# Expert tiles of 256 rows with both weights stationary in 64-column halves

## The edit

A tile has 256 rows (TW) where it had 128, and there are 23 slots where there were 39. Both weights of an expert are copied to the fixed place and are stationary in halves of 64 columns; each half writes its own half of the partitions of the sum. The second product thus comes out turned (output columns on partitions), so that its bias is one column that VectorE adds; TensorE turns it back in two transposes and ScalarE scales it by the row's weight. Each tile has two scatters. The fillers are larger, and their memset stands later on GpSimd.

```diff
-    SLT = TOPK * T // P + E - 1
+    SLT = TOPK * T // TW + E - 1
...
-                nc.sync.dma_start(xg[i % XG][:], xs_d[bass.ds(r, P), :]).then_inc(xg_in[i % XG], 16)
+                nc.sync.dma_start(xg[i % XG][:], xs_d[bass.ds(r, TW), :].rearrange("(p s) d -> p s d", s=2)).then_inc(xg_in[i % XG], 16)
...
             for t in range(SLT):
-                pool.wait_ge(ty_out, t + 1)
-                gp.indirect_dma_start(eo_d, bass.IndirectOffsetOnAxis(xg[t % XG][:, DST:DST + 1].bitcast(U32), 0),
-                                      ysw[t % YW][:], None).then_inc(scattered[t % YW], 16)
+                for s in range(2):
+                    pool.wait_ge(ty_out, 2 * t + s + 1)
+                    gp.indirect_dma_start(eo_d, bass.IndirectOffsetOnAxis(xg[t % XG][:, s, DST:DST + 1].bitcast(U32), 0),
+                                          ysw[t % YW][:, s, :], None).then_inc(scattered[t % YW], 16)
...
-                    a.activation(tx[i % 2][:], ps[:, 7 * (i % 2), 0:P], ACT.Copy, scale=cols[:, NW:NW + 1]).then_inc(tx_out, 1)
+                    a.activation(tx[i % 2][:], ps[:, 7 * (i % 2), 0:TW], ACT.Copy, scale=cols[:, NW:NW + 1]).then_inc(tx_out, 1)
...
-                    wait(act, ty_out, t - 2)
-                    a.activation(b2w[t % 3][:], b2B[:, e[-1], :], ACT.Copy, scale=xg[t % XG][:, WT:WT + 1]).then_inc(b2w_out, 1)
...
+                if there(i - 3):
+                    t = i - 3
+                    act.wait_ge(ty_full, t + 1)
+                    if t >= YW:
+                        act.wait_ge(scattered[t % YW], 32 * (t // YW))
+                    for s in range(2):
+                        a.activation(ysw[t % YW][:, s, :], ps[:, 6, s * P:(s + 1) * P], ACT.Copy,
+                                     scale=xg[t % XG][:, s, WT:WT + 1]).then_inc(ty_out, 1)
...
-                    tr(ps[:, 7 * (i % 2), 0:P], xg[i % XG][:, 0:D], ident[:]).then_inc(tx_full, 1)
+                    for s in range(2):
+                        last = tr(ps[:, 7 * (i % 2), s * P:(s + 1) * P], xg[i % XG][:, s, 0:D], ident[:])
+                    last.then_inc(tx_full, 1)
...
-                        last = mm(ps[:, 1 + 2 * (t % 2) + j // 2, (j % 2) * P:(j % 2 + 1) * P],
-                                  w1[t % 3][:, j * P:(j + 1) * P], tx[t % 2][:], start=True, stop=True)
+                        for m in range(0, P, MH):
+                            last = mm(ps[m:m + MH, 1 + 2 * (t % 2) + j // 2, (j % 2) * TW:(j % 2 + 1) * TW],
+                                      w12[t % 3][:, j * P + m:j * P + m + MH], tx[t % 2][:], start=True, stop=True)
                         if j % 2 == 1:
                             last.then_inc(tup_full, 1)
+                if there(i - 3):
+                    t = i - 3
+                    pe.wait_ge(yT_ev, t + 1)
+                    wait(pe, ty_out, 2 * t)
+                    for s in range(2):
+                        last = tr(ps[:, 6, s * P:(s + 1) * P], yT[t % 2][:, s * P:(s + 1) * P], ident[:])
+                    last.then_inc(ty_full, 1)
                 if there(i - 2):
                     t = i - 2
-                    wait(pe, ty_out, t - 1)
+                    wait(pe, yT_ev, t)
...
-                        last = mm(ps[:, 5 + t % 2, 0:D], hT[t % 2][:, j, :], W[:, e[-2], H + j * P:H + (j + 1) * P],
-                                  start=(j == 0), stop=(j == HB - 1))
+                        for m in range(0, P, MH):
+                            last = mm(ps[m:m + MH, 5, 0:TW], w12[t % 3][:, H + j * P + m:H + j * P + m + MH], hT[t % 2][:, j, :],
+                                      start=(j == 0), stop=(j == HB - 1))
                     last.then_inc(td_full, 1)
...
-                wait(dve, tup_full, 2 * (i - 2))
-                v.tensor_copy(w1[i % 3][:], W[:, e, 0:H]).then_inc(w1_out, 1)
+                wait(dve, td_full, i - 2)
+                v.tensor_copy(w12[i % 3][:], W[:, e, :]).then_inc(w12_out, 1)
...
-                    v.scalar_tensor_tensor(out=ysw[t % YW][:], in0=ps[:, 5 + t % 2, 0:D], scalar=xg[t % XG][:, WT:WT + 1],
-                                           in1=b2w[t % 3][:], op0=ALU.mult, op1=ALU.add).then_inc(ty_out, 1)
...
+                if there(i - 2):
+                    t = i - 2
+                    dve.wait_ge(td_full, t + 1)
+                    wait(dve, ty_full, t - 1)
+                    v.tensor_scalar(yT[t % 2][:], ps[:, 5, 0:TW], bT[:, HB, bass.ds(e[-2], 1)], None, ALU.add).then_inc(yT_ev, 1)
```

More of the change, by code:

```diff
@@ L54, in xattn_moe_kernel @@
     TOPK = 2
-    R = T + P
+    TW = 2 * P
+    R = T + TW
     ROW = D + 4
@@ L58, in xattn_moe_kernel @@
     YB = 3
-    SLT = TOPK * T // P + E - 1
+    SLT = TOPK * T // TW + E - 1
     G = 6
     SLG = (SLT + 3 + G - 1) // G
-    XG = 10
+    XG = 8
     YW = 4
-    ZT = E + E
+    ZE = 2 * E
+    ZT = ZE + 2 * (E - 1)
     NCOL = HB + 3
     LAST = B - 1
+    MH = P // 2
     assert D == P and NT == 16 and NC == 4 and E == 8 and LQ == 2 * P and 2 * KD == P and T % CH == 0 and B == 8
@@ L88, in xattn_moe_kernel @@
     ot = out.rearrange("b (p s) d -> p b s d", s=2)
-    xs_d = nc.dram_tensor("sorted_scratch", (E * R + E * P, ROW), F32, kind="Internal").ap()
+    xs_d = nc.dram_tensor("sorted_scratch", (E * R + (E - 1) * TW, ROW), F32, kind="Internal").ap()
     eo_d = nc.dram_tensor("expert_out_scratch", (TOPK * T + ZT * P, D), F32, kind="Internal").ap()
@@ L144, in xattn_moe_kernel @@
         eR = sb("eR", [P, E])
-        io16 = sb("io16", [P, NT])
+        io8T = sb("io8T", [P, T // TW])
         ioT = sb("ioT", [P, SLT])
@@ L149, in xattn_moe_kernel @@
         nE = sb("nE", [P, E])
-        cmp16 = sb("cmp16", [P, E, NT])
+        cmp8T = sb("cmp8T", [P, E, T // TW])
         ntile = sb("ntile", [P, E])
@@ L192, in xattn_moe_kernel @@
         b1_s = sb("b1_s", [E, H])
-        bT = sb("bT", [P, HB, E])
+        b2_s = sb("b2_s", [E, D])
+        bT = sb("bT", [P, HB + 1, E])
         bvB = sb("bvB", [P, D])
@@ L211, in xattn_moe_kernel @@
         ph1.close()
[L212 to L218, removed]
+        xg = [sb(f"xg{i}", [P, 2, ROW]) for i in range(XG)]
+        tx = [sb(f"tx{i}", [P, TW]) for i in range(2)]
+        w12 = [sb(f"w12{i}", [P, 2 * H]) for i in range(3)]
+        hT = [sb(f"hT{i}", [P, HB, TW]) for i in range(2)]
+        yT = [sb(f"yT{i}", [P, TW]) for i in range(2)]
+        ysw = [sb(f"ysw{i}", [P, 2, D]) for i in range(YW)]
         eo = sb("eo", [P, NT, TOPK, D])
@@ L277, in xattn_moe_kernel @@
         tails, cnt_full, starts, tables = sem("tails"), sem("cnt_full"), sem("starts"), sem("tables")
-        bias_in, eo_in = sem("bias_in"), [sem(f"eo_in{c}") for c in range(NC)]
+        eo_in = [sem(f"eo_in{c}") for c in range(NC)]
         up_done, relu_out, down_done = sem("up_done"), sem("relu_out"), sem("down_done")
@@ L284, in xattn_moe_kernel @@
         tx_full, tx_out, tup_full = sem("tx_full"), sem("tx_out"), sem("tup_full")
-        w1_out = sem("w1_out")
+        w12_out = sem("w12_out")
         thA_out, thB_out, td_full = sem("thA_out"), sem("thB_out"), sem("td_full")
-        b2w_out, ty_out = sem("b2w_out"), sem("ty_out")
+        yT_ev, ty_full, ty_out = sem("yT_ev"), sem("ty_full"), sem("ty_out")
         comb_out, out_st = sem("comb_out"), sem("out_st")
@@ L344, in _ @@
             nc.sync.dma_start(b1_s[:], eb1).then_inc(rest_in, 16)
+            nc.sync.dma_start(b2_s[:], eb2).then_inc(rest_in, 16)
             nc.sync.dma_start(bvB[:], bv.partition_broadcast(P)).then_inc(rest_in, 16)
@@ L359, in _ @@
                     load_keys(craw[b % 2], b + 2, ctx_in[b % 2])
-                if b == 0:
+                if b == 3:
                     sp.wait_ge(zero_out, 1)
-                    nc.sync.dma_start(xs_d[E * R:E * R + E * P, :].rearrange("(j p) d -> p j d", p=P),
-                                      blank[:, E:ZT, :]).then_inc(zero_in, 16)
+                    nc.sync.dma_start(xs_d[E * R:E * R + (E - 1) * TW, :].rearrange("(j p) d -> p j d", p=P),
+                                      blank[:, ZE:ZT, :]).then_inc(zero_in, 16)
                 if b > 0 and b + 1 < B:
@@ L369, in _ @@
                     load_weights(2 * b + 3)
-            sp.wait_ge(pv_done, 2 * B)
-            nc.sync.dma_start(b2B[:], eb2.partition_broadcast(P)).then_inc(bias_in, 16)
             sp.wait_ge(tails, 1)
@@ L378, in _ @@
                 r = sp.value_load(taili[0:1, e:e + 1], min_val=0, max_val=E * R)
-                nc.sync.dma_start(xs_d[bass.ds(r, P), :], blank[:, e, :]).then_inc(zero_in, 16)
+                nc.sync.dma_start(xs_d[bass.ds(r, TW), :].rearrange("(p s) d -> p s d", s=2),
+                                  blank[:, 2 * e:2 * e + 2, :]).then_inc(zero_in, 16)
             sp.wait_ge(zero_in, 16 * (E + 1))
@@ L385, in _ @@
             for i in range(SLT):
-                r = sp.value_load(starti[0:1, i:i + 1], min_val=0, max_val=E * R + (E - 1) * P)
```

(65 more changed lines are left out.)

## The program it belongs to

```python
x = x + xattn(layernorm(x), ctx, ctx)
y = layernorm(x); normed = y * rsqrt(mean(y * y) + 1e-8) * norm_weight
shared = relu(normed @ sw1 + sb1) @ sw2 + sb2          # 128 -> 512 -> 128
scores, idx = top_k(sigmoid(flat @ router_w.T), 2)     # flat: normed as 2048 x 128
w = scores / (sum(scores) + 1e-6)
h = relu(einsum('td,edh->teh', flat, ew1) + eb1)       # 8 experts, 128 -> 512
eo = einsum('teh,eho->teo', h, ew2) + eb2              # 512 -> 128
x = x + shared + sum over the two chosen experts of w * eo
```

## The kernel as it stood

| | value |
|---|---|
| median of three runs | 242.76 us |
| the profiled execution's own time | 243.8 us |
| its span, first to last instruction | 242.1 us |
| PE (TensorE matmul) busy | 220.7 us, 91% |
| PEld (TensorE weight load) busy | 178.8 us, 74% |
| DVE (VectorE) busy | 165.5 us, 68% |
| ACT (ScalarE) busy | 133.0 us, 55% |
| POOL (GpSimd) busy | 115.7 us, 48% |
| mean granted TensorE clock | 0.979 |
| first expert products (L950), PE busy | 41.9 us, 312 records |
| second expert products (L962), PE busy | 41.2 us, 312 records |
| expert scatters (L536), POOL busy | 37.3 us, 39 instructions of 957 ns |

### Profiler output for the unedited kernel

How to read it: one execution, slowest core, us unless ns; L and a number is a source line. 1 busy time by engine, 2 the same in 40 slices (tenths; PEclk the granted TensorE clock), 3 DMA queues, 4 the chain that set the end, 5 groups by cost and what they waited for, 6 DMA issues and landing times.

```text
span 242.1 us, 5698 instructions
## 1 busy us (share of the span) xinstructions
PE 220.7 (91%) x1637; PEld 178.8 (74%) x1637; DVE 165.5 (68%) x574; ACT 133.0 (55%) x335; POOL 115.7 (48%) x188
## 2 busy tenths in 40 slices
PE   5988899999999999999999977999999999999930
PEld 4864566666666657556869857999999999999820
DVE  2686687979987878788766850676657676766154
ACT  2228676767474757756624322666666666666400
POOL 2626415163548584757747730244455544546300
PEclk9999999999999999999999997999999999999995
DMA  5983808172405030121031132222232222211295
GB/s 190 350 275 97 238 1 262 51 238 73 136 22 156 17 99 5 50 73 38 22 122 45 60 113 56 68 69 66 76 86 67 68 70 77 69 45 37 47 326 180
DMA packets 23712, 25.06 MB, mean 104 GB/s; under 512 B 4025, under 2 KB 18186, under 8 KB 23682
## 3 DMA queue, kind: packets, MB, share of 16 engines
q1 hardware_dynamic: 20596, 19.61, 27.4%
q0 software_dynamic: 2272, 4.72, 6.0%
q10 hardware_dynamic: 814, 0.37, 0.5%
HBM read 17.84 MB, written 6.85 MB: 102 GB/s over the span
## 4 chain that ended last, share of the span: by engine, by line
PE 74%; DVE 10%; DMA 6%; ACT 3%; issue 2%; SPq 1%; ACTq 1%; POOL 0%; POOLq 0%; DVEq 0%
PE ps L950 14%; PE ps L962 14%; PE ps L763 10%; PE ps L728 9%; PE ps L746 6%; PE ps L884 4%; DVE mx L1051 3%; PE ps L696 3%; DMA eo<-expert_out_scratch 3%; PE ps L938 2%; DVE mx L1054 2%; ACT probs L561 1%; PE ps L710 1%; DVE pT L1062 1%; DMA rows<-in_L_ffn_sb_dram 1%
## 5 line engine op out<-in xcount | busy, mean ns | idle before, releaser
L536 POOL DMA_INDIRECT expert_out_scratch<-ysw,xg x39 | 37.3, 957 | 47.8 <-DVE ysw L1257 47.5
L465 POOL DMA_INDIRECT sorted_scratch<-yr,sloti x32 | 32.2, 1007 | 23.8 <-DVE sloti L1138 16.4
L1264 DVE TENSOR_SCALAR hT<-ps,bT 128x128 f32<-128x128 f32 x78 | 23.8, 346 | 27.9 <-PE ps L950 27.7
L950 PE MATMUL ps<-tx,w 128*128 128x128 f32 x312 | 41.9, 277 | 0.3 <-DVE xa L1144 0.3
L962 PE MATMUL ps<-W,hT 128*128 x312 | 41.2, 275 | 0.0
L950 PEld LDWEIGHTS ps<-tx,w 128*128 128x128 f32 x312 | 38.6, 194 | 0.4 <-DVE xa L1144 0.4
L962 PEld LDWEIGHTS ps<-W,hT 128*128 128x128 f32 x312 | 38.0, 192 | 0.0
L571 ACT COPY pT<-ps 128x512 f32<-128x512 f32 (+2 forms) x48 | 23.4, 545 | 14.3 <-PE ps L746 14.1
L667 ACT ACTIVATE hT<-ps,bT 128x128 f32<-128x128 f32 x78 | 24.5, 363 | 11.8 <-PE ps L950 11.7
L746 PE MATMUL ps<-ident,probs 128*128 128x128 f32 x208 | 30.3, 279 | 0.3 <-ACT pT L571 0.3
L728 PE MATMUL ps<-cT,q 64*128 64x512 f32 (+2 forms) x128 | 26.9, 526 | 2.2 <-ACT probs L561 2.2
(11 more groups left out here) (183 smaller groups left out, 365.6 us busy)
## 6 DMA issues: line engine op xcount, KB each, us to landing
W<-in_L_ffn_ew_dram SPq DMA_DIRECT2D x16, 256.0 KB, 4.7
craw<-in_ctx_dram SPq DMA_DIRECT2D x8, 384.0 KB
cpv<-in_ctx_dram SPq DMA_DIRECT2D x8, 384.0 KB
xg<-sorted_scratch SPq DMA_DIRECT2D x39, 66.0 KB, 1.9
eo<-expert_out_scratch SPq DMA_DIRECT2D x8, 256.0 KB, 5.0
out_dram<-xa SPq DMA_DIRECT2D x4, 256.0 KB, 2.9
xa<-in_x_dram SPq DMA_DIRECT2D x1, 768.0 KB, 5.7
expert_out_scratch<-ysw,xg POOLq DMA_INDIRECT x39
```

The lines of the kernel that those rows point to most:

```text
L465: gp.indirect_dma_start(xs_d, bass.IndirectOffsetOnAxis(sloti[b % 2][:, s, k:k + 1], 0), yr[b % YB][:, s, k, :], None).then_inc(sorted_in[ ...
L536: gp.indirect_dma_start(eo_d, bass.IndirectOffsetOnAxis(xg[t % XG][:, DST:DST + 1].bitcast(U32), 0), ysw[t % YW][:], None).then_inc(scatte ...
L950: last = mm(ps[:, 1 + 2 * (t % 2) + j // 2, (j % 2) * P:(j % 2 + 1) * P], w1[t % 3][:, j * P:(j + 1) * P], tx[t % 2][:], start=True, stop= ...
L1264: last = v.tensor_scalar(hT[t % 2][:, j, :], ps[:, 2 + 2 * (t % 2), (j - 2) * P:(j - 1) * P], bT[:, j, bass.ds(e[-1], 1)], 0.0, ALU.add, A ...
```

## Timing with the edit

The kernel now needs 14.4% more time.

The changed kernel takes 277.31 us (median of four runs, 276.69 to 280.77) against 242.9 us for the kernel before (median of four runs, 242.53 to 243.75): ratio 1.144, 95% interval 1.134 to 1.154. That is 34.4 us slower, beyond the upper end of the forecast range (273 us). The profiled spans are 275.8 and 242.1 us, so the traces have 33.7 us of difference to place. Of all runs told here one, of the kernel before with 46 slots (258.41 us), was in a slower state, and its ratio is taken from the other three.

A forecast was written before the change was run, and what follows sets the result against it. TensorE was taken to bound the expert stage. The sum was 242.8 + 24.6 (tiles) - 0.5 (routing tables) + 1.5 (end) = 268.4 us, lowered to 266.5 us for better pairing, 8 times in 10 within 258 to 273 us.

The forecast's parts named there:

- direction: Whole kernel: the change makes it slower, chance 0.93; faster 0.05, within 0.5% 0.02.
- TensorE bounds the stage: Expert stage: TensorE runs without a gap, 39 tiles of 1.90 us before, 23 of 4.29 us after, 24.6 us more.
- the other engines stay behind it: Expert stage: ScalarE, VectorE and GpSimd get about 2 to 2.5 us of work a tile, less than TensorE.
- saved weight loads buy nothing: Expert products: half the weight columns with twice the moving columns cost about a full pass; fewer weight loads save no time.
- the padding: Expert tiles: each expert can end in a part-filled tile; 23 tiles of 256 rows are the work of 46 old tiles.
- four turnings at 112 ns in a tile: Expert tile on TensorE: two turnings for x and two for y, 4 x 112 ns of the tile's 4.29 us.
- The price of a half-width pass: Expert products on TensorE: 120 ns a pass, read from the attention's value product, 32 passes a tile.
- The head of the stage: Ahead of the first tile: routing tables shrink from 39 to 23 slots, which may give back half a microsecond.
- The tail: After the last tile: a turning, ScalarE, two scatters and VectorE's addition put 1 to 2 us more on the chain.
- the deduction for better pairing: Expert products: the shared moving block may pair better than the attention's products, so the sum of 268.4 is lowered to 266.5 us.

## Looking back

### Why the prediction was wrong

**The main cause of the outcome.** The change made the kernel 34.4 us slower for two reasons of about equal size. Tiles of 256 rows round every expert's rows up twice as coarsely: 23 slots of 256 have room for 46 old tiles where 39 were run, and the kernel before with 46 slots, the scratch sized for them and nothing else changed, took 256.13 us, 13.3 us more (13.0 without its longest run). And weights in halves of 64 columns make TensorE leave half-width products for full-width turnings (transposes), and come back, twice in each tile, at about 0.30 us each time: with full-width weights put back the changed kernel took 263.88 us instead of 277.31, 13.4 us less. The rest, 34.4 - 13.3 - 13.4 = 7.7 us, was not isolated by a run. The traces put into it 2.1 us of cycle, for a tile with full-width weights is 3.89 us against 2 x 1.90 before (its two extra turnings, less what longer passes save), 2.2 us between the row counts and the first tile, where the filler writes doubled, some 1.7 us at the ends of the expert stage, and 1.25 us ahead of the row counts, where TensorE's first wait for setup rows ended later; 0.7 us came back behind the last scatter. That is 6.6 us. The 1.1 us left is where the traces (33.7 us in all, 13.8 for the changes of width) differ from the medians (34.4 and 13.4).

**Right: direction, and that TensorE bounds the stage.** The forecast was that the engine stays without a gap, that the other engines stay behind it, and that saved weight loads buy nothing. The trace shows TensorE busy for 40.00 us of 40, the others for 17.4 to 17.9 (2.0 us a tile each, 2 to 2.5 forecast), and a full-width pass of 256 columns at 215 ns against 2 x 107 ns for its halves. "Without a gap" held for the busy time alone: inside it each change of width lost time.

**Right: the padding.** The forecast counted 23 tiles of 256 rows as the work of 46 old tiles, seven more than before; with 46 slots the kernel before took 1.90 us for each of the seven.

**The step that failed: four turnings at 112 ns in a tile.** The prediction took the price of a turning from a stretch in which all weights are full width. Between half-width products a pair of turnings holds TensorE for 0.36 us instead of 0.22, and the passes next to it wait too. In all an excursion to full width (a group of turnings between two half-width products) costs about 0.30 us beyond its instructions. With the turnings of x moved next to those of y, one excursion a tile instead of two, a tile took 0.30 us less (4.49 to 4.19) and the kernel 270.76 us. With each pair of turnings done twice, a turning added only 115 ns, and the kernel took 287.28 us. With full-width weights, so without any change of width, the tile was 3.89 us and the kernel took 263.88. The Trainium skill, TensorEngine Tiling (Array Packing), section Tiling Modes (Key Properties), states that "Changing tiling mode (not just tile) drains the TensorE"; the three runs and the 0.38 us without a weight load ahead of the first turning agree with it, as does the full-width variant, where that load starts 0.22 us ahead of its turning. The same page of the Trainium skill, section Restrictions and Gotchas (Feature Incompatibilities), lists the transpose mode for float32 input among what column tiling excludes, so by it the turnings could not have joined the halves; no run here shows that.

**The price of a half-width pass was right for the wrong reason.** The prediction read 120 ns from twelve passes of the attention that ran from 84.23 to 85.67 us, up to the start of the next full-width turning. That distance holds one change of width: twelve passes at the pure rate of 107 ns are 1.28 us of the 1.44, and 0.16 us is what a product loses to an excursion. The whole price stood in the trace of the kernel before, in single starts of these passes, in TensorE's next row and in its weight loads:

```profile
84.49 0.60 PE L763 MATMUL ps<-pT,cpv 128*64 128x256 f32 x4
...
84.71 0.60 PE L763 MATMUL ps<-pT,cpv 128*64 128x256 f32 x4
...
85.36 0.39 PE L763 MATMUL ps<-pT,cpv 128*64 128x256 f32 x2
...
86.37 1.95 PE L763 MATMUL ps<-pT,cpv 128*64 128x256 f32 x14
...
85.67 0.53 PEld L746 LDWEIGHTS ps<-ident,probs 128*128 128x128 f32 x5 [0.39 <-issue]
86.37 0.63 PEld L763 LDWEIGHTS ps<-pT,cpv 128*64 128x64 f32 x8 [0.17 <-issue]
```

Pairs start 0.22 us apart (84.49 and 84.71), but 0.31 us go by from the last pair (85.36) to the turning (85.67). The five turnings hold the engine from 85.67 to 86.37, 0.70 us where 5 x 112 ns are 0.56: 0.14 us more, as in the changed kernel (0.36 for 0.22), with the same gaps in the loads, 0.39 and 0.17 us. So 0.30 us for an excursion could be read before the change. The forecast had a tile at 4.29 us. Against the measured 4.49 us its four turnings were 0.28 us too cheap, and its 32 passes, which took 117 ns, 0.08 us too dear: 0.20 us in all, and 23 x 0.20 = 4.6 us. The prediction then took another 1.9 us off its sum of 268.4 because the halves might pair better. They do pair at 107 ns, but the time does not end up lower.

**The head of the stage had the wrong sign.** Half a microsecond was to come back from smaller routing tables. Some came back on VectorE (an instruction over the slots fell from 0.48 to 0.35 us), but the chain there runs through the filler writes: the last one took 4.29 us in the changed kernel against 2.35 before, and the first turning came 2.21 us later after the row counts. The prediction did not look at these writes, though the diff doubles them. Another 1.25 us arose before the row counts. TensorE's first wait for the small setup rows ended at 7.89 us instead of 6.16. The kernel before with 46 slots had it at 6.32 us; of the variants of the changed kernel, with the same loads at their start, two had it at 7.91 and 8.24 us, but the full-width one at 6.50. So this delay is not in every trace of the change, and what sets it stays open.

**The tail.** 1 to 2 us were forecast for the longer way of the last tile. The trace shows about 1.7 us at the ends of the stage together (a lower clock at its start included) and 0.68 us less behind the start of the last scatter's transfer, 1.0 us in all and at the lower edge of that forecast.

**The miss added up.** The forecast was 266.5 us, 10.8 us short. Of that 4.6 us is the tile, 1.9 the deduction for better pairing, 2.7 the head (2.2 us longer where 0.5 was to come back), and 1.25 the part ahead of the row counts; the tail took back 0.5. The last 0.8 us is between the profiled executions and the medians.

### What to carry to other kernels

Count the work units before the shape of one: where a group's rows are rounded up to whole tiles, the padding grows with the tile, and here it alone cost 13.3 us. Halving the stationary width buys no time while products keep the array busy (215 ns for one full pass, 2 x 107 ns for two halves), and each visit to the other width costs about 0.3 us, so if halves are needed, gather all full-width work of a cycle in one place. A rate read from a trace should come from the distance between like instructions, not from a stretch that ends at the start of another kind, and what such a stretch has beyond that rate is a price of its own. A busy share of 100% does not say that nothing is lost: it stood at 40.00 us of 40 with tiles of 4.49 and of 3.89 us alike.

### What was not expected of the hardware

- Half-width passes on the two halves start together: 0.01 us apart (194.22 and 194.23), and pair followed pair after about 0.214 us, at a granted clock of 1.00.
- A change between half-width and full-width weights costs about 0.30 us there and back, whether two or four turnings stand in between (tiles of 4.49 and 4.93 us); five turnings in the attention show the same (0.16 and 0.14 us).
- The setup rows, loaded by the same instructions, let TensorE go on at 6.50 us in the full-width variant and at 7.89 us in the changed kernel, 1.39 us apart; 1.02 us of it was left at the row counts (137.01 and 138.03 us).
